# Half-height matrix products, gates spread by DMA and reordered VectorE steps in a convolution, attention and expert kernel

## The chip, the cores and the metric

One core of a Trainium2 chip. The metric is device microseconds of one execution of the whole kernel; the median of three runs of the kernel before is 800.37 us (800.19 to 800.56).

## What is computed

Eight images of 64 channels and 56 x 56 pixels. Each goes through a gated 3x3 convolution on a GroupNorm (32 groups), linear attention and a mixture of eight experts, the last two on LayerNorms over the channels of each pixel ("token"). Cut to what matters:

```python
x = x + conv3x3(gn(x), weight * A_w) * sigmoid(conv3x3(relu(conv3x3(gn(x), se_w1)), se_w2))
t = tokens(x)                                   # (8, 3136, 64)
q, k, v = split_heads(ln(t) @ W_qkv)            # 4 heads of 32
context = softmax(k, over tokens).T @ v         # per head
t = t + (q * scale @ context) @ W_out + b_out
z = ln(t)
probs = softmax(z @ router_w.T); rw, re = top_k(probs, 2); rw /= rw.sum()
out = z
for e in range(8):
    out += combine[:, e] * (gelu(z @ w1[e] + b1[e]) @ w2[e] + b2[e])   # combine: rw at re, else 0
x = image(t + out)
```

## The kernel before

Each engine has a program of its own, ordered by semaphores that are written out by hand. The 3136 pixels of an image lie as two halves of 1568 on the 128 partitions (64 channels each); a half is cut into four chunks of 392 pixels (`CK`), a chunk into four tiles of 98 tokens (`TL`). Three images are in work at once: `body(c, a, m)` does the convolution of image c, the attention of a = c - 1 and the experts of m = c - 2 (three names in all the programs below). Ten such bodies run; the six of them from the third on are a loop of three turns with two bodies each.

TensorE's order in a body is: experts(m, 0) with the transposes of a's normalised tokens and `key_range` between its steps; `keys`; experts(m, 1) with `context` and the folds; experts(m, 2) with `attention_out`; `centre_tokens` of the attention's result; `se_conv` and conv chunks 0 to 3 with the second transposes, the router's `logits` and the sigmoid gates' products between them; experts(m, 3) with `centre_tokens` of c's convolution and `turn_weights`.

What the change touches, by the lines of the profile:

- Normalised tokens are kept as two float16 numbers, high and low, stacked on the partitions: 64 rows high, 64 rows low (`split_tok`, `split1`, `split2`; L462 on GpSimd writes the low part, L561 on ScalarE the high one, L570 copies the transposed ones). A product with high weights and one with low weights, each over all 128 rows, make up one float32-like product.
- Experts, a chunk of 392 pixels and an expert pair p, for both halves h, so eight steps j = 2p + h a chunk: two products of w1 into one of two banks `pz` (L1306), four products of a 0/1 selector with the transposed router weights `combT` into `pb` or `pc[1]`, which spread each expert's weight over its 64 rows (L1313), Gelu on ScalarE from `pz` to `hid` (L612), the product of the two on VectorE (L985, `hg`), and a float32 product of w2 one pair later (L1286, in `second`, which at p = 0 also adds the token itself, L1277, and the biases, L1281).
- Keys: `key_range` (L1138) and VectorE's maxima (L879) give a bound for the softmax. Each group of 392 keys is then multiplied out with tokens as the stationary operand (L1161, two parts) into one of two banks, goes through the exponential (L580) and is summed with the tokens (L1149). `gn_average` (L1060), a small product on which VectorE's GroupNorm chain for c waits (L803), stands behind group 4.
- `gated` (L925) on VectorE multiplies a conv chunk by its sigmoid gate, after the whole `router` (L939 to L962), which is a chain where each step waits for the one ahead. GpSimd adds the residual (L455).
- The LayerNorm of c runs between the steps of experts(m, 3): sums (L835), `guess_root` (L848, L671, L672), twelve small steps of Newton's method on GpSimd for each half of the tokens (`root_rows`, L479 to L482), `scale_rows` (L840). The scalings of the second half stand in experts(0) of the next body.
- SP issues all loads and the shifted copies `xs` (L386) and `zsh` (L394); GpSimd's queue stores the results.

## Time and profile before

The profiled execution took 802.63 us, its span from first to last instruction 801.0 us.

| | busy us | share of the span | instructions |
|---|---|---|---|
| TensorE, products | 664.7 | 83% | 7032 |
| TensorE, weight loads | 410.7 | 51% | 7032 |
| VectorE | 502.2 | 63% | 1178 |
| ScalarE | 428.3 | 53% | 763 |
| GpSimd | 242.7 | 30% | 382 |

The mean granted clock of TensorE is 0.938 of full speed. The DMA queues move 36.70 MB, 46 GB/s over the span. A busy TensorE counts overlapping products once, but the end of each is modelled, so distances between starts are of more use than durations. In the rows below, a line of a timeline is start, duration, engine, line, operation, output <- inputs, shape and count, and in brackets the idle time ahead of it and who ended it.

### The profile page before, as it was taken

The page shows a single profiled execution, that of the slowest core. Times are in us where ns is not written, and L with a number is a line of the kernel's source. Part 1 is how long each engine was busy: PE and PEld are TensorE (multiplying, and loading weights), DVE is VectorE, ACT ScalarE, POOL GpSimd, SP SyncE. Part 2 cuts the span into 40 slices and gives each one's busy share as a digit, 9 for nine tenths or more (in the row PEclk, how much of TensorE's full clock was granted, in tenths as well). Part 3 has the DMA queues.
Part 4 walks back from the last instruction along what each step waited for, and adds up shares of the span by engine and source line. Part 5 has one row for each costly group of instructions (what it writes and reads, how often), then busy time and mean ns, then how long its engine had stood idle before and what let it go on. Part 6 is the DMA issues. An engine that isn't in the chain of part 4 may idle for free.

```text
span 801.0 us, 19055 instructions
## 1 busy us (share of the span) xinstructions
PE 664.7 (83%) x7032; PEld 410.7 (51%) x7032; DVE 502.2 (63%) x1178; ACT 428.3 (53%) x763; POOL 242.7 (30%) x382
## 2 busy tenths in 40 slices
PE   0666695899889987999889986999889988994695
PEld 0444463555546554656546554656546555653342
DVE  6655265766677575765777565865777566455653
ACT  1234454666466546576466546676456556654442
POOL 0142524243252225143342235152343134112000
PEclk9985898899999998899999999999989998996798
DMA  6350204020510131120510141120511100100011
GB/s 176 87 124 1 44 24 105 1 45 2 128 37 13 39 89 44 41 45 4 126 41 12 34 93 39 42 44 6 124 42 22 24 7 1 42 2 0 16 26 41
DMA packets 6532, 36.70 MB, mean 46 GB/s; under 512 B 1248, under 2 KB 1824, under 8 KB 5536
## 3 DMA queue, kind: packets, MB, share of 16 engines
q1 hardware_dynamic: 5152, 28.96, 16.2%
q0 software_dynamic: 1280, 6.42, 3.4%
q8 instruction: 60, 0.98, 0.5%
q14 instruction: 40, 0.33, 0.1%
HBM read 21.19 MB, written 6.42 MB: 34 GB/s over the span
## 4 chain that ended last, share of the span: by engine, by line
PE 52%; DVE 22%; issue 10%; ACT 9%; POOL 4%; DMA 1%; DVEq 0%; ACTq 0%; SPq 0%; POOLq 0%
PE pz L1306 10%; PE py L1286 5%; PE pc L1286 5%; PE pt L1161 4%; PE pc L1149 4%; DVE ss L835 3%; DVE hg L985 3%; PE pc L1313 2%; ACT xc L551 2%; PE pb L1313 2%; PE pt L1076 2%; PE pz L1212 2%; ACT sq L552 2%; PE pt L1252 2%; PE pt L1138 2%
## 5 line engine op out<-in xcount | busy, mean ns | idle before, releaser
L612 ACT ACTIVATE hid<-pz 128x392 f32<-128x392 f32 x256 | 126.1, 499 | 118.0 <-PE pz L1306 116.9
L1306 PE MATMUL pz<-split,w 128*128 128x392 f16 x512 | 135.2, 347 | 33.6 <-DVE hg L985 25.8
L462 POOL TENSOR_TENSOR split_tok<-xln,split_tok 98x512 f16<-98x512 f32 x64 | 78.0, 1244 | 142.0 <-ACT split_tok L561 142.0
L985 DVE TENSOR_TENSOR hg<-pb,hid 128x392 f32<-128x392 f32 x128 | 72.2, 564 | 55.4 <-ACT hid L612 52.4
L443 POOL TENSOR_TENSOR xp<-xf,xp 64x784 f16<-64x784 f32 x30 | 48.1, 1634 | 146.3 <-ACT xp L519 146.3
L985 DVE TENSOR_TENSOR hg<-pc,hid 128x392 f32<-128x392 f32 x128 | 72.2, 564 | 30.7 <-ACT hid L612 29.3
L1306 PEld LDWEIGHTS pz<-split,w 128*128 128x128 f16 x512 | 37.3, 102 | 87.5 <-DVE hg L985 57.1
L1286 PE MATMUL pc<-hg,all 128*64 128x392 f32 x256 | 58.7, 539 | 9.8 <-DVE hg L985 9.8
L455 POOL TENSOR_TENSOR res<-res,cg 128x392 f32<-128x392 f32 x32 | 31.6, 1018 | 109.7 <-DVE cg L925 109.7
L580 ACT ACTIVATE expk<-pt 98x512 f32<-98x512 f32 x64 | 37.4, 597 | 46.1 <-PE pt L1161 46.1
L840 DVE TENSOR_TENSOR xln<-xc,root 98x504 f32<-98x504 f32 x64 | 48.9, 798 | 20.9 <-POOL root L482 20.3
L835 DVE TENSOR_REDUCE ss<-sq 98x8 f32<-98x512 f32 x64 | 42.9, 682 | 26.7 <-ACT sq L552 26.7
L1286 PE MATMUL py<-hg,all 128*64 128x392 f32 x256 | 55.6, 513 | 0.4 <-DVE hg L985 0.4
L561 ACT ACTIVATE split_tok<-xln 98x512 f16<-98x512 f32 x64 | 38.9, 633 | 23.1 <-DVE xln L840 23.1
L470 POOL TENSOR_TENSOR t<-ao,res 128x392 f32<-128x392 f32 x32 | 31.9, 1020 | 58.7 <-ACT ao L588 58.7
L1313 PEld LDWEIGHTS pb<-combT,all 128*128 128x128 f16 x512 | 38.5, 103 | 20.1 <-issue 4.2
L1313 PEld LDWEIGHTS pc<-combT,all 128*128 128x128 f16 x512 | 37.6, 101 | 19.2 <-issue 2.8
L1149 PE MATMUL pc<-expk,xln 98*64 98x128 f32 x512 | 43.2, 291 | 4.3 <-ACT expk L580 3.5
L1115 PE MATMUL pc<-xp,wse 128*32 128x392 f16 x768 | 38.1, 341 | 10.3 <-DVE xp L830 10.3
L1161 PE MATMUL pt<-wk,split 128*98 128x128 f16 x512 | 43.2, 229 | 3.1 <-DVE wk L891 3.0
L1313 PE MATMUL pb<-combT,all 128*128 128x98 f16 x512 | 45.7, 215 | 0.0
L1313 PE MATMUL pc<-combT,all 128*128 128x98 f16 x512 | 44.7, 212 | 0.0
(213 smaller groups left out, 1242.8 us busy)
## 6 DMA issues: line engine op xcount, KB each, us to landing
xf<-in_x SPq DMA_DIRECT2D x14, 784.0 KB, 8.2
res<-in_x SPq DMA_DIRECT2D x16, 392.0 KB, 10.7
out_y<-t POOLq DMA_DIRECT2D x16, 392.0 KB, 4.6
xs<-xp SPq DMA_DIRECT2D x8, 420.5 KB, 3.9
xs<-xp SPq DMA_DIRECT2D x8, 413.2 KB, 5.7
zsh<-zt SPq DMA_DIRECT2D x72, 12.7 KB
all<-in_pack SPq DMA_DIRECT2D x1, 907.5 KB, 10.4
xf<-in_x SPq DMA_DIRECT2D x2, 448.0 KB, 6.4
```

Source lines behind the costliest of these rows:

```text
L443: g.tensor_tensor(lo, xv[:, k * XR:(k + 1) * XR, :], lo, ALU.subtract).then_inc(xlo_ready, 1)
L462: g.tensor_tensor(split_tok[:, t, C:P], xln[:, t, :], split_tok[:, t, 0:C], ALU.subtract).then_inc(done, 1)
L561: s.activation(split_tok[:, t, 0:C], xln[:, t, :], ACT.Copy).then_inc(ln_hi, 1)
L612: s.activation(hid[j % 2][:], pz[j % 2][:, 0:CK], ACT.Gelu, scale=1.0 / (TS * WS)).then_inc(h_act, 1)
L835: v.tensor_reduce(ss[:, k * 2 * NQ:(k + 1) * 2 * NQ], sq[k % 2][:], AX.X, ALU.add).then_inc(ln_ss, 1)
L840: v.tensor_tensor(xln[:, t, 1:C], xc[:, t, 1:C], bc(root[:, t], C - 1), ALU.mult).then_inc(ln_norm, 1)
L985: v.tensor_tensor(hg[j % 4][:], pw[j % 2][:, 0:CK], hid[j % 2][:], ALU.mult).then_inc(hg_ready, 1)
L1149: last = mm(pc[0][q % 2 * C:(q % 2 + 1) * C, 0:HID], xln[:, (ck * NQ + q) * 2 + h, :], expk[n % 3][:, q, :], start=(n == 0 and q < 2), sto ...
L1161: last = mm(pt[n % 2][0:TL, q * HID:(q + 1) * HID], split1[:, n * CK + q * TL:n * CK + (q + 1) * TL], wk16[:, part, :], start=(q == 0 and ...
L1286: last = mm(out_y[h][:, 0:CK], w2_sb[:, p, :], hg[(2 * p + h) % 4][:], start=False, stop=(p == NP - 1), skip_group_check=True)
L1306: last = mm(pz[j % 2][:, 0:CK], w1_16[:, part, p, :], split2[m.par][:, o:o + CK], start=(part == 0), stop=(part == 1))
L1313: last = mm(pw[j % 2][:, q * TL:(q + 1) * TL], sel_sb[:, q, p, :], combT[m.par][:, h, ck * TL:(ck + 1) * TL], start=True, stop=True)
```

## The change

- `split_tok` is laid out as [part, token tile, channel], so that a transpose takes the same part of both halves: rows 0 to 63 are now half 0, rows 64 to 127 half 1, and the high and low parts stand in different columns of `split1` and `split2`.
- Products over 64 rows: w1, `key_range` and the key products use rows 0 to 63 for half 0 and rows 64 to 127 for half 1, in turns, each into a bank of its own. High x high, low x high and high x low are three products; low x low, a part of the old sum, is gone. Attention output, token term and logits use matrices that hold both halves (block diagonal, `m16`, `tokid`, `wr_both`) over all 128 rows.
- Four banks for the experts' first layer and for the keys instead of two; Gelu writes back into its bank; six `hg` buffers; `second` runs two pairs later instead of one.
- The selector products are gone. VectorE adds up the two experts' weights in one more step of the router (`gate_cols`), TensorE transposes them (`turn_gates`, ahead of experts(3)), ScalarE copies them to SBUF (`copy_gates`), and SP stores them to HBM and loads them back with each row read for 64 partitions: eight loads of two DMAs for an image (`load_gates`) into four slots. VectorE multiplies by `gates`.
- `gated` 0 to 3 stand inside the router, after 14, 15, 20 and all of its steps.
- The LayerNorm steps in experts(3) stand later: scalings at steps 5 and 6 instead of 4 and 5, the sum of the last chunk at 7, the second guess after the experts.
- The key shift is copied in two places, by VectorE and ScalarE. The loop is unrolled into ten bodies. SP loads the next image at the end of a body and the residual within the next. `gn_average` stands in the keys after the sums of four groups (ck = 1) and the products of the last pair.

```diff
-                            last = nc.tensor.transpose(dst[:, o:o + TL], split_tok[:, (k * NQ + q) * 2 + h, :],
+                            last = nc.tensor.transpose(dst[:, o:o + TL],
+                                                       split_tok[:, part, t:t + 2, :].rearrange("p t c -> p (t c)"),
                                                        ident16[0:TL, 0:TL])
...
+            def load_gates(m, ck, pair):
+                sp.wait_ge(gate_stored, (m.n + 1) * 16)
+                wait(sp, hg_ready, (m.n * NCK + ck - 2) * 2 * NP + 4 * pair + 4)
+                slot = ck % 2 * 2 + pair
+                for e in range(2):
+                    rows = gates_hbm[e].rearrange("(x k n) -> x k n", x=2 * NP, k=NCK)[4 * pair:4 * pair + 4, ck, :]
+                    sp.dma_start(gates[slot][e * C:(e + 1) * C, :, :], rows.unsqueeze(0).to_broadcast([C, 4, CK])
+                                 ).then_inc(gates_loaded[slot], 16)
...
+            def body(c, a, m, coming):
+                if m is not None:
+                    load_gates(m, 2, 0)
+                    load_gates(m, 2, 1)
...
+                        load_residual(c)
+                        pair_rows(c)
+                if m is not None:
+                    load_gates(m, 3, 0)
+                    load_gates(m, 3, 1)
+                if c is not None:
+                    shift_taps(c)
+                if coming is not None:
+                    load_image(coming)
+                if a is not None:
+                    store_gates(a)
+                    for ck in range(2):
+                        for pair in range(2):
+                            load_gates(a, ck, pair)
...
+                    s.activation(ph[j % 4][:, 0:CK], ph[j % 4][:, 0:CK], ACT.Gelu,
+                                 scale=1.0 / (TS * WS)).then_inc(h_act, 1)
...
+                gated_if(0)
                 step(v.tensor_reduce(k2, oh2[:], AX.X, ALU.max))
+                gated_if(1)
                 step(v.tensor_tensor(oh2[:], oh2[:], bc(k2, E), ALU.is_equal))
...
+                step(v.tensor_tensor(gate_cols.rearrange("p e n t -> p t n e"), oh1[:].rearrange(split_e, e=2),
+                                     oh2[:].rearrange(split_e, e=2), ALU.add))
                 step(v.tensor_tensor(lg[:], oh1[:], oh2[:], ALU.add))
+                gated_if(2)
...
-                               4: when(c, scale_rows, c, 0),
-                               5: when(c, lambda: (scale_rows(c, 1), ln_sum(L, 2))),
-                               6: when(c, lambda: (ln_sum(L, 3), guess_root(c, 1)))})
+                               5: when(c, lambda: (ln_sum(L, 2), scale_rows(c, 0))),
+                               6: when(c, scale_rows, c, 1),
+                               7: when(c, lambda: ln_sum(L, 3))})
+                if c is not None:
+                    guess_root(c, 1)
...
+                for ck in range(NCK):
+                    add_chunk(2 * ck)
+                    add_chunk(2 * ck + 1)
+                    if ck + 2 < NCK:
+                        products_high(ck + 2)
+                        products_low(ck + 2)
+                    if ck in between:
+                        between[ck]()
...
+                        for n, (part, w) in enumerate(((0, 0), (1, 0), (0, 1))):
+                            o = part * HALF + ck * CK
+                            for h in range(2):
+                                last = mm(ph[p % 2 * 2 + h][:, 0:CK], w1_16[half(h), w, p, :],
+                                          split2[m.par][half(h), o:o + CK], start=(n == 0), stop=(n == 2))
...
-                    for q in range(NQ):
-                        last = mm(pw[j % 2][:, q * TL:(q + 1) * TL], sel_sb[:, q, p, :],
-                                  combT[m.par][:, h, ck * TL:(ck + 1) * TL], start=True, stop=True)
...
+                if a is not None:
+                    turn_gates(a)
```

## Rows read from the trace of the kernel before

**Rows 1.** Stretches: from:to, length, engines' busy us, PE clock, DMA share, GB/s.

```profile
140.00:675.73 535.73, 484.77 (x5263) 298.62 (x5263) 361.17 (x835) 318.72 (x573) 184.71 (x285) 0.97 0.19 43
408.45:498.85 90.40, 79.78 (x879) 49.56 (x878) 60.73 (x140) 53.74 (x96) 31.13 (x50) 0.99 0.22 48
757.66:801.00 43.34, 32.59 (x298) 16.49 (x296) 19.90 (x37) 15.92 (x32) 2.16 (x4) 0.95 0.16 38
```

**Rows 2.** Timeline of TensorE, at a turn of the loop.

```profile
498.85 0.52 PE L1094 MATMUL pt<-all,split_tok 98*128 98x98 f16 x8 [2.78 <-issue]
```

**Rows 3.** Timeline of TensorE inside experts(2).

```profile
447.83 0.34 PE L1313 MATMUL pc<-combT,all 128*128 128x98 f16 x4
448.09 0.88 PE L1286 MATMUL py<-hg,all 128*64 128x392 f32 x4
448.90 0.51 PE L1306 MATMUL pz<-split,w 128*128 128x392 f16 x2
449.25 0.34 PE L1313 MATMUL pb<-combT,all 128*128 128x98 f16 x4
449.42 0.49 PE L1306 MATMUL pz<-split,w 128*128 128x392 f16 x2
```

**Rows 4.** Groups by line, TensorE: count, busy us, mean ns, idle ahead.

```profile
L1306 PE MATMUL pz<-split,w 128*128 128x392 f16 x512 | 135.2, 347 | 33.6 <-DVE hg L985 25.8 <-DVE cg L925 7.8
L1313 PE MATMUL pb<-combT,all 128*128 128x98 f16 x512 | 45.7, 215 | 0.0
```

**Rows 5.** Timeline of TensorE, a convolution chunk on half-width tiles.

```profile
471.57 2.18 PE L1212 MATMUL pz<-xp,wc 128*64 128x392 f16 x24
```

**Rows 6.** Timeline of TensorE in the keys.

```profile
424.30 0.65 PE L1161 MATMUL pt<-wk,split 128*98 128x128 f16 x8
424.88 0.66 PE L1149 MATMUL pc<-expk,xln 98*64 98x128 f32 x8
...
427.80 0.38 PE L1060 MATMUL pc<-gn_mv,conv_all 128*128 128x2 f32 x2
```

**Rows 7.** Timelines of VectorE and TensorE where the router ends.

```profile
389.29 0.42 DVE L959 TENSOR_TENSOR lg<-oh 98x256 f32<-98x256 f32 x1
...
390.82 0.56 DVE L925 SCALAR_TENSOR_TENSOR cg<-pb,gate_sb 128x392 f32<-128x392 f32 x1
...
392.00 0.50 PE L1306 MATMUL pz<-split,w 128*128 128x392 f16 x2 [1.30 <-DVE cg L925]
```

**Rows 8.** Timelines of VectorE and GpSimd, LayerNorm in experts(3) and experts(0).

```profile
405.65 0.17 DVE L672 TENSOR_SCALAR root<-rt 98x16 int32<-98x16 int32 x1
...
409.20 0.22 POOL L482 TENSOR_TENSOR root<-root,rt 98x16 f32<-98x16 f32 x1
...
410.99 0.67 DVE L840 TENSOR_TENSOR xln<-xc,root 98x504 f32<-98x504 f32 x1
```

**Rows 9.** Timeline of VectorE, GroupNorm's chain and the product behind it.

```profile
428.22 0.16 DVE L803 COPY gn_s<-pc 128x2 f32<-128x2 f32 x1 [1.00 <-PE pc L1060]
...
433.48 0.57 DVE L985 TENSOR_TENSOR hg<-pb,hid 128x392 f32<-128x392 f32 x1
```

**Rows 10.** Timeline of TensorE, where the first convolution starts.

```profile
455.48 2.20 PE L1115 MATMUL pc<-xp,wse 128*32 128x392 f16 x48
```

**Rows 11.** TensorE after its idle time in experts(3), and the stretch behind.

```profile
407.11 1.41 PE L1286 MATMUL pc<-hg,all 128*64 128x392 f32 x4 [1.57 <-DVE hg L985]
...
408.00:409.00 1.00, 1.00 (x9) 0.55 (x8) 0.44 (x1) 0.00 (x0) 0.77 (x4) 0.50 0.00 0
```

**Rows 12.** DMA engines while full, and a copy's time to landing.

```profile
386.00:391.00 5.00, 4.08 (x42) 2.07 (x40) 4.66 (x12) 1.12 (x4) 0.00 (x0) 1.00 1.06 225
...
xs<-xp SPq DMA_DIRECT2D x8, 413.2 KB, 5.7
```

**Rows 13.** Timeline of VectorE, the last router and the last sum.

```profile
746.26 0.42 DVE L959 TENSOR_TENSOR lg<-oh 98x256 f32<-98x256 f32 x1
...
792.45 0.57 DVE L971 SCALAR_TENSOR_TENSOR t<-pc,t 128x392 f32<-128x392 f32 x1 [0.98 <-PE pc L1286]
```

More of the change, by code:

```diff
@@ L107, in image, with pipeline @@
     return Img(k, k % 2, k // 2) if 0 <= k < B else None
[L110 to L117 removed]
+def pipeline(body):
+    for it in range(-1, B + 1):
         body(image(it + 1), image(it), image(it - 1))
@@ L413, in _ @@
             sp.dma_start(conv_all[:], conv_pack).then_inc(conv_loaded, 16)
-            pipeline(sp, body)
+            for it in range(-1, B + 1):
+                body(image(it + 1), image(it), image(it - 1), image(it + 2))
         @block.gpsimd
@@ L506, in body @@
                     store(m)
-            pipeline(pool, body)
+            pipeline(body)
         @block.scalar
@@ L1204, in fold_out @@
                 pe.wait_ge(a_done, a.n + 1)
-                mm(pt[0][:, 0:C], a1_sb[:], wout_sb, start=True, stop=True).then_inc(m_mm, 1)
+                flat = wout_pad[:].rearrange("p k c -> p (k c)")
+                for h in range(2):
+                    last = mm(pt[0][half(h), 0:P], a1_sb[:, half(h)], flat[:, (1 - h) * C:(3 - h) * C],
+                              start=True, stop=True)
+                last.then_inc(m_mm, 1)
             def conv(c, ck, between={}):
@@ new lines, in experts @@
+                for p in range(NP):
+                    if 2 * p in between:
+                        between[2 * p]()
+                    if m is not None:
+                        if ck > 0 or p >= 2:
+                            pe.wait_ge(hg_ready, ((m.n * NCK + ck) * NP + p - 1) * 2)
+                        for n, (part, w) in enumerate(((0, 0), (1, 0), (0, 1))):
+                            o = part * HALF + ck * CK
+                            for h in range(2):
+                                last = mm(ph[p % 2 * 2 + h][:, 0:CK], w1_16[half(h), w, p, :],
+                                          split2[m.par][half(h), o:o + CK], start=(n == 0), stop=(n == 2))
+                                if n == 2:
+                                    last.then_inc(h_mm, 1)
+                    if 2 * p + 1 in between:
+                        between[2 * p + 1]()
+                    if m is not None and p >= 2:
+                        second(m, ck, p - 2)
+                    elif m is not None and before is not None:
+                        second(m, before, p + 2)
```

309 lines of the change are left out of this document (164 added, 145 removed).

## The prediction

> **What bounds the kernel now.** I read the table of stretches first, cut at the six starts of one loop body [rows 1]: six periods between 140.00 and 675.73 us, 89.3 us each on average, with the first image ahead of them and the drain of the last two behind. In the period shown in the middle TensorE is busy for 79.78 of 90.40 us, VectorE 60.73, ScalarE 53.74, the DMA engines 0.22 of theirs: TensorE sets the pace. This one is one of the two that end on the loop's jump, with 2.78 us of "issue" there [rows 2]; it is 1.1 us over the average, so I put the two jumps at 2.2 us and a period without one at 88.9. Then the timeline of TensorE inside a period, for what its time is made of, and last the timelines of the other engines at the places where TensorE idles, to see what is late next once it has less to do.
>
> **TensorE's work, by kind.** A pair of full-array products of L1306 takes 0.35 us to the next start, four selector products of L1313 take 0.17 us, and an expert pair of L1286 takes 0.81 us from start to start [rows 3]. Going from full array to half-width tiles costs a little: L1313 to L1286 is 0.26 instead of 0.17 us.
> Removed: the selector products, 32 groups an image (L1313 has 512 instructions in each of two banks, 1024 over 8 images, 4 to a group [rows 4]): 32 x 0.17 = 5.4 us.
> L1306: 64 products an image become 96 of 64 rows, in pairs on the two halves of the array. If a pair runs at once, that is 48 slots for 64: -16 x 0.165 = -2.6 us. No row shows half-height tiles. The nearest are half-width ones: 24 products of the convolution in about 2.1 us, 0.088 us each, where a full one of 392 columns takes 0.165 [rows 5]. So one end of the price is the full overlap, the other none: 96 slots, +5.3 us. I take the overlap, since that row is nearest. The Trainium skill (TensorE: Matmul & The Clock Gate, Part 3) says that products on different row groups run at once, but gives four of them a speedup of 3.07, not 4; by that a pair would take 1.30 times one product, L1306 would save 0.3 us instead of 2.6 and the sum below would be -6.2. No run here shows half-height tiles yet; the half-width row says 1.07.
> Keys: 64 products at 0.073 us (8 in 0.58 [rows 6]) become 96 half-height ones, -1.2 us with overlap, +2.3 without; the eight range products save 0.65 us or nothing.
> Added: attention output goes from 16 half-width to 12 full products (+0.4 us), the token term of `second` from half-width to full (+0.6), two transposes of the gates (some 0.4; eight f32 products take 0.6 in rows 6, and half or twice that bounds it). Sum with overlap: -5.4 -2.6 -1.9 +1.4 = -8.5 us an image.
>
> **What of that reaches the end.** Nothing like all of it, as TensorE then waits for others. I follow one period on the marks of the trace, from the logits on.
> *Router and gated products.* VectorE does the gated products after the whole router now: the router's sum of both experts starts at 389.29, the first gated product at 390.82, TensorE's experts(3) at 392.00 after 1.30 us of waiting for it [rows 7]. Changed: two gated products (0.48 us each) stand inside the router, their inputs are there, and `gate_cols` (0.43) comes ahead of the sum: 389.29 + 0.96 + 0.43 = 390.7. Only then can TensorE transpose the gates (`turn_gates` stands before experts(3) in its queue, so a wait for the router takes the place of that for the gated products): experts(3) starts at about 391.3, 0.7 us earlier. ScalarE copies the gates after its last sigmoid and reloads its Gelu table behind that copy, also about 0.7 us earlier than now.
> *Later LayerNorm.* VectorE's second guess ends at 405.82, GpSimd's twelve steps on it at 409.42, and `scale_rows(2)` stands at 410.99 behind experts' products [rows 8]. In the new order `scale_rows(0)` still waits for GpSimd's first root (guess 0.6 us earlier than now), then come two sums, two scalings and the last three products, and the second guess ends near 404.85: root at 408.45, `scale_rows(2)` at 408.5, 2.5 us earlier. Up to there TensorE has spare time, so its own saving of about 4 us in experts(3) and experts(0) buys nothing more.
> *Keys.* Ranges, the maximum (its copy now on VectorE and ScalarE both) and the exponentials follow 1.4 us earlier, the exponentials only 0.6, as the Exp table now loads behind ScalarE's copy. `gn_average` is put after four chunks and the products of a fourth pair; I get 427.1 for its 427.80 [rows 6], so VectorE's GroupNorm chain, which waits for it [rows 9], starts 0.8 us earlier, and the first expert product of chunk 1 stands at 432.75 instead of 433.48 [rows 9]. The gain so far is given back to 0.75 us.
> *Experts 1 and 2.* Here TensorE is the bound. With four banks in place of two, and 6.1 instead of 7.9 us a chunk (now 4 x (0.70 + 0.34 + 0.81) + 0.5 for the token and bias terms; then 4 x (0.50 + 0.81) + 0.5 and 0.4 for the changes of tile), chunk 1 is held by ScalarE's four image splits and ends 3.0 us early, chunk 2 gives 1.6 more: `se_conv` starts at 450.9 instead of 455.48 [rows 10].
> *Convolutions.* The second LayerNorm and the router hang on the attention sum, not on TensorE; nothing more there.
> So a period is 4.6 us shorter at full clock. Against that stands the clock: TensorE idles 1.57 us in experts(3), and just after the granted clock is 0.50, the lower of its two levels, 1.2 GHz; an expert pair then takes 1.41 us for 0.88 [rows 3, 11]. With less to do it idles more in experts(3) and experts(0), and a drop there can last into the keys. The bound from below is 0; from above, all TensorE work on the path in experts(0) (some 3 us) and the first 2 us of the keys takes 1.8 times its time: 4 us. I take 1.5, nearer to the one drop that the rows show.
>
> **Gates by DMA.** An image stores 100 KB and loads 16 x 401 KB = 6.4 MB. VectorE waits for it, with everything behind it. While loads from HBM keep the engines full they move 225 GB/s, and a DMA of 413.2 KB issued behind one of the same size lands 5.7 us after its issue [rows 12]. So one pair of loads (803 KB) takes 3.6 us, and a single pair lands some 6 us after its issue. No row shows one 25 KB region read 64 times in rows of 1.6 KB. In the steady state the copy is ready at 391.75, the store lands by 396.5 and the first pair by 403, needed at 406.6; the rest are issued a whole chunk ahead, 29 us of transfers in 85. Seventeen more issues on SP's queue (about 0.55 us each) stand behind waits that are over by the time `pair_rows` and `shift_taps` are due. Cover gone, each us of lateness of the first pair costs one us a period.
>
> **Ends of the run.** Unrolling takes the jump's 2.2 us. The first image: gated products before the router's end, -1.5; longer weight preparation, +1. The last period without GroupNorm lets the saving of experts 1 and 2 and the keys through: -5. The drain now takes 757.66 to 793.0 for four chunks, 8.8 us each [rows 1, 13]. There the gates are on the path: the last router's sum starts at 746.26 [rows 13], so the copied gates leave at about 747.9, are stored by 751 and the first pair is there at about 757.4; seven pairs more at 3.6 us end at 782.4 (chunks of 6.1 us would end a little sooner), and products, last expert pair and sum take 3.4 us: 785.8 instead of 793.0, -7.2.
> Sum: six periods x (4.6 - 1.5) = 18.6; + 2.2 + 0.5 + 5 + 7.2 = 33.5 us off the span of 801.0, so 767.5. The profiled run took 802.63 us in all, the median of the runs is 800.37, 0.6 below that span: 767.
>
> **Rivals.**
> *A, all of it.* The clock holds, as in all but some 3 us of a period now: 6 x 1.5 = 9 us more off, and experts 1 lets its whole saving through (1 us a period, if the image splits fall behind the products): 15 us, 752.
> *B, the clock.* It stays low from experts(3) to the keys in each period: the other bound, 4 us for 1.5, 6 x 2.5 = 15 us: 782. For it: the rows above. Against: the idle spans are broken by transposes and ranges. The Trainium skill would go further (same page, HAM oscillation: idle gaps that come back in a loop put the clock to half at every turn of it); the trace agrees with its one drop a period in rows 11, and shows none at the shorter gaps.
> *C, late gates.* The same 25 KB is read 64 times over; at half the rate the steady state still holds (first pair at 406.6, its due time), but the drain's seven pairs take 25 us more: 792. At a quarter of it 6.4 MB take 114 us a period and everything turns slower by far; no row speaks for that.
> *D, no overlap (slower).* If two 64-row products don't run together, the first layer costs 5.3 instead of saving 2.6, the keys 2.3 instead of saving 1.2, and nothing is saved in the ranges: 12 us over the forecast's work, of which chunk 1, chunk 2 and the keys, about 7 us, lie where TensorE is the bound. A period is 88.9 - 3.1 + 7 = 92.8 us: 801 + 6 x 3.9 - 2 - 4 = 818. It decides from the point where a pair takes over 1.7 times one product. The nearest row, half-width tiles at 1.07 times, speaks against it.
>
> **How the numbers follow.** A measurement of this kernel can tell about 0.2% from no change. Forecast 767, its own range 758 to 776: chance 0.40. A 0.18, B 0.20, C 0.08 (one in four of it slower), D 0.10, and 0.04 for small losses that just cancel the gain, half of it within 0.2%. So faster 0.86, the same 0.02, slower 0.12. The range leaves out the fast third of A, D, and the slow end of C: 748 to 798.
>
> **What would show it.** Right: no L1313 groups; pairs of products on the two halves that start together and about 0.5 us for six; `turn_gates` waiting for the router; TensorE idle in experts(3) and experts(0) with `scale_rows` behind GpSimd's root; GroupNorm's chain behind `gn_average`; periods of 84 to 87 us; VectorE waiting for gates in the drain only. Wrong: six products in 1 us; waits for the gates inside the periods; a granted clock of 0.50 for more than 6 us a period; a wait of `gated` for its sigmoid inside the router.

## The result and the profile after

The changed kernel takes 794.97 us (median, 794.26 to 797.25), the kernel before 800.46 us beside it: ratio 0.9943, 95% interval 0.9921 to 0.9965. So it is faster by 0.6%, where 4% were forecast. The profiled execution took 797.25 us with a span of 795.4 us, 27.9 us more than the span the forecast came to (801.0 - 33.5 = 767.5). Two of the six runs of e5, in the table of experiments, took 816.9 us at a lower granted clock and are left out of its time.

| | before | after |
|---|---|---|
| TensorE products, busy us | 664.7 | 612.7 |
| TensorE instructions | 7032 | 6520 |
| VectorE busy us | 502.2 | 512.5 |
| ScalarE busy us | 428.3 | 422.0 |
| bytes by DMA, MB | 36.70 | 88.09 |
| mean granted clock | 0.938 | 0.899 |

I cut both runs at the starts of `se_conv`, which give six periods in each. In the kernel before they sum to 532.41 us (102.07 to 634.48), in the changed one to 532.38 us. **The whole steady part gained nothing.** The gain lies in what follows the last of these marks (166.5 us before, 157.3 after), less 3.7 us that the first image lost (the mark of the second image is at 105.73 instead of 102.07). The table of stretches of the changed kernel, cut like that, columns as in [rows 1]; the last two periods and the line that sums all six:

```profile
461.02:547.79 86.77, 72.36 (x814) 40.30 (x813) 61.13 (x140) 52.24 (x99) 30.87 (x46) 0.96 0.56 125
547.79:638.11 90.32, 76.10 (x816) 42.37 (x815) 61.40 (x140) 52.35 (x99) 30.84 (x46) 0.91 0.54 120
sum 532.38, PE 443.30 PEld 246.92 DVE 364.54 ACT 310.59 POOL 184.16; mean PE 73.88 PEld 41.15 DVE 60.76 ACT 51.77 POOL 30.69
```

TensorE is busy for 73.9 us a period, some 6 less than before, and the mean granted clock in the two periods shown is 0.96 and 0.91. In the middle period of [rows 1] it was 0.99; over all six it was 0.97 before and is 0.92 after.

**The work went as forecast.** There are no groups of selector products any more, and the row pairs overlap. In the timeline of TensorE, the products of w1 for the two halves start at the same time, and the next pair 0.17 us behind, which is what one full-array product of 392 columns takes in [rows 3] (two in 0.35):

```profile
488.68 0.34 PE L1415 MATMUL pb<-split,w 64*128 64x392 f16 x1 [0.37 <-DVE cg L993]
488.69 0.34 PE L1415 MATMUL pc<-split,w 64*128 64x392 f16 x1
488.86 0.33 PE L1415 MATMUL pb<-split,w 64*128 64x392 f16 x1
488.86 0.33 PE L1415 MATMUL pc<-split,w 64*128 64x392 f16 x1
```

By the estimate that I had weighed from a figure of the Trainium skill (TensorE: Matmul & The Clock Gate, Part 3: four row tiles, of 32 rows, 3.07 times as fast) a pair would have taken 1.30 times one product. It takes 1.0 times here, and the measurement decides.

**The router.** This is VectorE in the same steps of a router in the steady part (first two lines) and in the last router, where no convolution runs beside it (last two):

```profile
483.13 1.58 DVE L1033 SCALAR_TENSOR_TENSOR oh<-oh,top 98x256 f32<-98x256 f32 x2
...
486.77 1.38 DVE L1042 TENSOR_TENSOR comb<-lg,comb 98x512 f16<-98x512 f32 x1
...
744.64 0.88 DVE L1033 SCALAR_TENSOR_TENSOR oh<-oh,top 98x256 f32<-98x256 f32 x2
...
747.10 0.69 DVE L1042 TENSOR_TENSOR comb<-lg,comb 98x512 f16<-98x512 f32 x1
```

The two steps of L1033 take 1.58 instead of 0.88 us, L1042 takes 1.38 instead of 0.69; in the kernel before, where nothing ran beside them, the sum of [rows 7] and its neighbours took the short times. GpSimd's residual adds now fall on them:

```profile
481.79 2.18 POOL L502 TENSOR_TENSOR res<-res,cg 128x392 f32<-128x392 f32 x2 [9.14 <-DVE cg L993]
486.48 1.12 POOL L502 TENSOR_TENSOR res<-res,cg 128x392 f32<-128x392 f32 x1 [2.51 <-DVE cg L993]
```

and TensorE waits for the router ahead of the gate transposes:

```profile
485.40 0.39 PE L1359 MATMUL pt<-all,lg 98*128 98x98 f32 x2 [1.07 <-DVE lg L1036]
...
486.32 1.99 PE L1162 MATMUL pt<-all,res 128*98 128x128 f32 x16
```

`centre_tokens` starts 11.97 us behind the logits, to the hundredth as before, and the first expert product 11.37 us behind them, where it was 11.28.

**The key ranges.** TensorE with the first, second and last range (L1224), the work between them and the key shift (L1262), then VectorE in the same stretch:

```profile
502.57 0.34 PE L1224 MATMUL pt<-split,wk 64*128 64x392 f16 x2 [1.37 <-ACT split L617]
506.12 0.51 PE L1224 MATMUL pt<-split,wk 64*128 64x392 f16 x2 [3.20 <-DVE kmax L947]
506.40 1.21 PE L1415 MATMUL pz<-split,w 64*128 64x392 f16 x6
...
509.29 1.54 PE L1396 MATMUL py<-hg,all 128*64 128x392 f32 x4
...
513.03 0.34 PE L1224 MATMUL pt<-split,wk 64*128 64x392 f16 x2 [0.72 <-DVE kmax L947]
...
517.11 0.24 PE L1262 MATMUL pc<-nd,ones 128*65 128x128 bf16 x1
```

```profile
502.80 0.68 DVE L908 TENSOR_TENSOR xln<-xc,root 98x504 f32<-98x504 f32 x1 [1.54 <-POOL root L529]
...
504.94 1.03 DVE L947 TENSOR_REDUCE kmax<-pt 128x1 f32<-128x392 f32 x2
```

The second range needs the bank that VectorE's maximum frees, and that maximum stands in VectorE's queue behind the scaling of the second half of the tokens, which waits for GpSimd's root. TensorE idles 1.37 and 3.20 us, and then everything runs at half speed: six products of w1 in 1.21 instead of 0.67 us, four of w2 in 1.54 instead of 0.88. The granted clock in 1 us of that idle time, in 1 us behind it, and in 1 us of a second slow stretch that follows the context product (next fence):

```profile
504.02:505.02 1.00, 0.00 (x0) 0.00 (x0) 1.00 (x3) 0.62 (x2) 0.67 (x1) 0.75 0.66 122
507.02:508.02 1.00, 1.00 (x11) 0.49 (x8) 0.65 (x2) 0.41 (x1) 0.71 (x2) 0.50 0.45 100
619.00:620.00 1.00, 1.00 (x4) 0.33 (x3) 0.70 (x3) 1.00 (x3) 1.00 (x2) 0.50 0.00 0
```

```profile
616.61 0.49 PE L1287 MATMUL pt<-wv_sum,g_sb 128*128 128x129 f32 x2 [2.23 <-DVE g_sb L964]
...
617.56 1.16 PE L1415 MATMUL pz<-split,w 64*128 64x392 f16 x6 [0.46 <-DVE hg L1068]
...
620.37 1.54 PE L1396 MATMUL pc<-hg,all 128*64 128x392 f32 x4
```

There TensorE had waited 2.23 us for `g_sb`, which VectorE copies only after GroupNorm's chain and scaling. The scaling L908 at 502.80 answers to L840 in [rows 8]. The slow stretch behind the ranges comes in each of the six periods, the one behind the context in four of them; the two without it are the short ones, of 86.8 and 87.0 us. The list of waits of TensorE over the six periods (total us, times, longest) has both waits at its top:

```profile
PE pt L1224 <- DVE kmax L947: 23.5, 12, 3.3
PE pt L1287 <- DVE g_sb L964: 13.4, 6, 2.2
PE pc L1235 <- ACT xc L632: 7.5, 6, 1.2
```

In the kernel before VectorE's maxima cost TensorE 3.6 us in the whole run.

**The drain.** VectorE's products with the gates wait for the DMA here and nowhere else, four times and 4.8 us together; the last line answers to the last of [rows 13]:

```profile
769.14 1.04 DVE L1068 TENSOR_TENSOR hg<-pz,gates 128x392 f32<-128x392 f32 x2 [1.18 <-DMA gates<-gates_hbm]
...
772.86 1.04 DVE L1068 TENSOR_TENSOR hg<-pz,gates 128x392 f32<-128x392 f32 x2 [1.51 <-DMA gates<-gates_hbm]
...
776.56 1.04 DVE L1068 TENSOR_TENSOR hg<-pz,gates 128x392 f32<-128x392 f32 x2 [1.25 <-DMA gates<-gates_hbm]
...
783.45 1.04 DVE L1068 TENSOR_TENSOR hg<-pz,gates 128x392 f32<-128x392 f32 x2 [0.84 <-DMA gates<-gates_hbm]
...
786.97 0.57 DVE L1052 SCALAR_TENSOR_TENSOR t<-pc,t 128x392 f32<-128x392 f32 x1 [0.98 <-PE pc L1396]
```

### The profile page after: what moved, and what is told of

It reads as the page before. It is cut to its first block, busy times and chain, and to the rows that moved or that the text cites. A ratio compares the mean times of both kernels' runs of the same rounds, so it can differ in the third digit from the quotient of the medians.

```text
span 795.4 us, 16394 instructions
## 1 busy us (share of the span) xinstructions
PE 612.7 (77%) x6520; PEld 342.5 (43%) x6520; DVE 512.5 (64%) x1190; ACT 422.0 (53%) x777; POOL 245.5 (31%) x382
## 2 busy tenths in 40 slices
DMA packets 43500, 88.09 MB, mean 111 GB/s; under 512 B 5600, under 2 KB 38944, under 8 KB 42528
## 4 chain that ended last, share of the span: by engine, by line
PE 45%; DVE 26%; ACT 11%; POOL 8%; issue 7%; DMA 3%; SPq 0%; DVEq 0%; ACTq 0%; POOLq 0%
PE py L1396 5%; PE pc L1202 5%; DVE hg L1068 4%; PE pz L1415 3%; PE pc L1396 3%; PE pz L1310 3%; DVE kmax L947 3%; PE pc L1235 3%; DVE xln L908 3%; ACT split L617 2%; PE pt L1162 2%; PE pb L1415 2%; PE pt L1339 2%; PE pt L1241 2%; PE pc L1180 2%
## 5 line engine op out<-in xcount | busy, mean ns | idle before, releaser
L1068 DVE TENSOR_TENSOR hg<-pz,gates 128x392 f32<-128x392 f32 x128 | 69.7, 560 | 40.3 <-ACT pz L672 35.3
L672 ACT ACTIVATE pz<-pz 128x392 f32<-128x392 f32 x128 | 60.1, 487 | 55.0 <-PE pz L1415 54.8
L908 DVE TENSOR_TENSOR xln<-xc,root 98x504 f32<-98x504 f32 x64 | 48.9, 798 | 23.9 <-POOL root L529 23.6
L1415 PE MATMUL pz<-split,w 64*128 64x392 f16 x384 | 50.2, 372 | 12.4 <-DVE hg L1068 12.2
L1068 DVE TENSOR_TENSOR hg<-pb,gates 128x392 f32<-128x392 f32 x64 | 35.8, 559 | 18.6 <-ACT pb L672 18.5
L672 ACT ACTIVATE pb<-pb 128x392 f32<-128x392 f32 x64 | 31.1, 486 | 31.4 <-PE pc L1415 31.3
L1415 PE MATMUL pb<-split,w 64*128 64x392 f16 x192 | 45.9, 349 | 2.3 <-DVE cg L993 2.3
L1224 PE MATMUL pt<-split,wk 64*128 64x392 f16 x64 | 13.3, 406 | 42.3 <-DVE kmax L947 32.6
L1415 PE MATMUL pc<-split,w 64*128 64x392 f16 x192 | 45.8, 349 | 0.0
L1235 PE MATMUL pc<-xc,xln 98*64 98x128 f32 x512 | 37.1, 297 | 9.5 <-ACT xc L632 9.5
L947 DVE TENSOR_REDUCE kmax<-pt 128x1 f32<-128x392 f32 x64 | 33.1, 559 | 15.3 <-PE pt L1224 15.3
L1310 PE MATMUL pz<-xp,wc 128*64 128x392 f16 x384 | 39.3, 335 | 0.0
```

The lines of the kernel that those rows point to most:

```text
L672: s.activation(ph[j % 4][:, 0:CK], ph[j % 4][:, 0:CK], ACT.Gelu, scale=1.0 / (TS * WS)).then_inc(h_act, 1)
L908: v.tensor_tensor(xln[:, t, 1:C], xc[:, t, 1:C], bc(root[:, t], C - 1), ALU.mult).then_inc(ln_norm, 1)
L947: v.tensor_reduce(kmax[:, n:n + 1], pt[i % 2][:, 0:CK], AX.X, ALU.max).then_inc(k_red, 1)
L1068: v.tensor_tensor(hg[hg_of(m, ck, j)][:], ph[j % 4][:, 0:CK], gates[slot][:, j % 4, :], ALU.mult).then_inc(hg_ready, 1)
L1235: last = mm(pc[0][q % 2 * C:(q % 2 + 1) * C, 0:HID], xln[:, (ck * NQ + q) * 2 + h, :], expk[n % 4][:, q, :], start=(n == 0 and q < 2), sto ...
L1310: last = mm(pconv[ck][h * C:(h + 1) * C, 0:CK], w, src[:, r:r + CROWS, tap % 3:tap % 3 + W], start=(n == 0), stop=(n == PASSES - 1))
```

## Experiments

In all runs the kernel before was timed beside them. "Period" is the mean of the six periods, from each run's profile; the clock is that of the profile.

| run | us | ratio to before (95%) | period | clock |
|---|---|---|---|---|
| kernel before | 800.46 | 1 | 88.74 | 0.938 |
| changed kernel | 794.97 | 0.9943 (0.9921 to 0.9965) | 88.73 | 0.899 |
| e6, before written out | 793.37 | 0.9907 (0.9886 to 0.9927) | 87.05 | 0.940 |
| e3, gated after | 808.48 | 1.0097 (1.0077 to 1.0117) | 90.44 | 0.888 |
| e4, maximum first | 795.32 | 0.9936 (0.9918 to 0.9954) | 88.69 | 0.896 |
| e5, LayerNorm early | 793.86 | 0.9913 (0.9879 to 0.9948) | 88.25 | 0.894 |
| e1, ranges filled | 788.84 | 0.9848 (0.9828 to 0.9868) | 87.96 | 0.922 |
| e9, keys filled | 784.60 | 0.9783 (0.9747 to 0.9819) | 86.60 | 0.924 |
| e2, both filled | 768.11 | 0.9588 (0.9561 to 0.9615) | 84.33 | 0.961 |
| e10, e2 with gated after | 774.70 | 0.9673 (0.9638 to 0.9708) | 85.49 | 0.957 |
| e7, gn_average early | 772.35 | 0.9646 (0.9619 to 0.9673) | 85.24 | 0.917 |
| e8, both filled, gn_average early | 756.54 | 0.9444 (0.9418 to 0.9471) | 83.15 | 0.957 |
| e11, e8 and statistics first | 752.81 | 0.9398 (0.9366 to 0.9431) | 82.19 | 0.955 |
| e12, e11 and maximum first | 751.11 | 0.9382 (0.9350 to 0.9414) | 82.25 | 0.952 |

### The loop written out alone (e6)

```diff
-    with eng.Fori(0, B // 2 - 1) as r:
-        body(Img(r * 2 + 2, 0, r + 1), Img(r * 2 + 1, 1, r), Img(r * 2, 0, r))
-        body(Img(r * 2 + 3, 1, r + 1), Img(r * 2 + 2, 0, r + 1), Img(r * 2 + 1, 1, r))
-    for it in (B - 1, B):
+    for it in range(1, B + 1):
```

> The kernel before with its loop of three turns written out as six bodies and nothing else. Forecast on record: the two jumps inside the steady part cost 2.2 us together, so 800.4 becomes 798.2. Rival: what the jump costs is the same as what a longer straight program costs in its place, or is hidden: within 0.5 us of 800.4. Third: a period is no longer shifted by the jumps against the clock's drops, and the time moves by some 3 us either way with the granted clock of single periods.

It gives 6 to 7 us, and the six periods 10.1 (522.31 for 532.41 us); the first image takes 2.4 us longer from the first `se_conv` to the second, so not all of that is left. None of the three came out. Of the 10.1 us, 6.1 lie in the two periods that hold a jump (91.74 and 90.34 us before, 88.07 and 87.91 in e6), more than the 4.9 us of "issue" there. Another 3.6 lie in the two periods behind them, where the kernel before had 3.4 and 6.8 us at the clock of 0.50 and e6 has none; whether that part is the jumps' doing was not tried. Without jumps a period is 86.6 us, or 87.9 to 88.1 with one slow stretch:

```profile
365.43:452.02 86.59, 79.00 (x878) 48.66 (x877) 60.01 (x139) 52.48 (x97) 30.41 (x46) 1.00 0.23 50
452.02:539.93 87.91, 80.41 (x878) 49.26 (x877) 59.97 (x139) 52.48 (x97) 30.43 (x46) 0.98 0.22 49
```

So the rest of the change, as it stands, brings nothing over the written-out loop (0.9943 against 0.9907).

### Work in TensorE's idle time (e1, e9, e2)

```diff
+            def keep_busy(bank, times):
+                for _ in range(times):
+                    mm(bank[:, 400:512], ident16, ident16[:, 0:112], start=True, stop=True, skip_group_check=True)
...
+                if ck < 2:
+                    wait(pe, ct_done, a.n)
+                    keep_busy(py, (24, 56)[ck])
                 pe.wait_ge(split_done, a.n * 2 * NCK + max(ck + 1, 2))
...
+                keep_busy(pc[0], 20)
                 for ck in range(NCK):
                     add_chunk(2 * ck)
...
+                keep_busy(pt[0], 40)
                 pe.wait_ge(g_done, a.n + 1)
```

e1 has the first of these three places, e9 the other two, e2 all. The added products are no part of what is computed, and nothing reads them.

> The changed kernel with 24 and 56 extra small products (128 rows and columns, 112 columns streamed, result never read) on TensorE ahead of the first and the second key range of each image, where TensorE idles 1.37 and 3.2 us and after which the granted clock shows 0.50 for some 6 us. Theory 1, the clock: what the idle time costs is mostly the slow stretch behind it. Then the clock stays at 1.00 there, the products between the second and the third range take half the time, the third range and the key shift come about 2 us earlier, and a period is 1.5 to 2 us shorter, so 795 becomes some 782 to 786. Theory 2, the wait: the maxima on VectorE set the pace whatever the clock. Then the clock stays up too, but the key shift moves by less than 0.5 us and the time stays at 793 to 796. Theory 3, given back: the shift comes 2 us earlier, but the GroupNorm chain (g_sb and context) does not, and the time stays at 793 to 796 as well.

At the ranges the clock stays at 1.00, but the period falls by 0.8 us only, as slow stretches stand at the keys and in experts(1). Stretches of e1, one in experts(1) and one across the context of an earlier period (columns as in [rows 1]):

```profile
523.00:527.00 4.00, 4.00 (x24) 1.55 (x22) 1.99 (x4) 2.47 (x5) 4.00 (x4) 0.50 0.24 49
435.22:439.22 4.00, 3.37 (x22) 1.67 (x24) 3.27 (x9) 4.00 (x7) 3.04 (x2) 0.60 0.00 0
```

The 788.84 us lie between the first theory (782 to 786) and the other two (793 to 796): part of what the ranges gain is handed over, and lost behind the next wait.

> Only the two fillings of the keys (20 small products ahead of the first sum, 40 ahead of the context), the key ranges left as in the changed kernel with their 3.2 us of idle time and the slow stretch behind it. Both fillings together gave 768.1, the one at the ranges alone 788.8, the changed kernel 795.0. If the two slow stretches are separate losses, this one is worth 788.8 - 768.1 = 20.7 us by itself: 774. If the loss at the ranges counts only where the other is gone, this gives 774 to 780. If the slow stretch in experts(1) is a late effect of the idle time at the ranges, it stays here, and the time is over 785.

It brings 10.4 us, half to two thirds of what the first two theories said; the slow stretch behind the ranges stays and is paid for now. That in experts(1) is gone, so it was no late effect of the ranges.

> The run with filled key ranges (788.84 us) and two more fillings: 20 small products ahead of the first sum of the keys (TensorE idles 1.25 us there) and 40 ahead of the context product (2.2 us), after which the granted clock still showed 0.50 for some 4 and 6 us in the periods of 88.7 us and 4 and 4 us in those of 87.1. Theory clock: the first four pairs of products of experts(1) run at half clock on the path, 2 to 3 us a period; with the clock held a period is 85 us and the time 774 to 778. Theory hand-over: chunk 1 is held by ScalarE's image splits and VectorE's order, not by TensorE; then the clock holds and the time stays within 1.5 us of 788.8. Third: TensorE's sum of work over a longer stretch sets the clock, the drops move to other places, and the time stays as well, with a mean granted clock near 0.92.

Both together bring 26.9 us, more than 6.1 and 10.4. The clock is 1.00 through these periods, each of 84.43 us:

```profile
441.48:525.91 84.43, 77.30 (x955) 46.31 (x955) 61.15 (x140) 52.23 (x99) 30.88 (x46) 1.00 0.58 129
525.91:610.34 84.43, 77.30 (x955) 46.32 (x954) 61.25 (x140) 52.24 (x99) 30.89 (x46) 1.00 0.58 128
```

The added products cost TensorE 7.6 us of busy time a period (45.4 us in six) and the kernel is about 3.5% faster for them. So the theory of the clock is the one that holds, by more than its 774 to 778: the half speed behind the waits costs 4.3 us a period (88.73 - 84.43). The wait at the context alone, with TensorE kept at 2.4 GHz through it, costs 1.4 (e8 below).

### The wait taken away instead of filled (e7, e8)

```diff
-                    keys(a, lambda: finish(m, 0), {1: when(c, gn_average, c)} if c is not None else {})
+                    keys(a, lambda: finish(m, 0), {0: when(c, gn_average, c)} if c is not None else {})
```

> The changed kernel with gn_average one place earlier in the keys, behind the sums of two groups and the products of the third pair instead of the sums of four and the products of the fourth pair. VectorE's statistics are ready about 1.5 us before TensorE comes to it now. Theory given back (on record: the gain ahead of the keys is lost at GroupNorm's chain, which waits for this product): chain, scaling, context and the first expert product of chunk 1 come 1.5 us earlier, and so the end of the period: 6 to 9 us less in all, 786 to 789. Rival: what follows the context is held by ScalarE's splits or by the clock at 0.50 there, and less than 0.5 us a period comes through: 792 to 796.

It is 22.6 us faster, about three times what the wait itself explained. The wait for `g_sb` falls from 2.2 to 0.4 us, so the slow stretch behind it goes too, and the periods behind the first are of 85.3 to 85.5 us. What is left of the lower clock is the stretch at the ranges:

```profile
443.76:529.09 85.33, 72.39 (x814) 40.29 (x813) 61.08 (x140) 52.13 (x99) 30.88 (x46) 0.96 0.56 127
```

> Everything that shortened the time so far together: filled key ranges (24 and 56 small products), gn_average one place earlier, 20 small products ahead of the first sum of the keys and 8 ahead of the context, whose wait should now be some 0.7 us. If clock and GroupNorm chain are two separate losses, they add up: 788.8 - 9 - (what the two further fillings bring, 0 to 12): 768 to 780. If they are one and the same loss (the slow stretch behind the context comes from that wait), the time is that of the better one alone, 784 to 788.

e8 has e7's edit and the fillings of e2, with 8 products instead of 40 ahead of the context. It takes 756.54 us, less than its first theory had: clock and GroupNorm chain add up as far as they are two losses. With the clock held in both, the earlier product is worth 84.43 - 83.06 = 1.4 us a period, which is what the first theory of e7 had; the other 2 us of e7 were the clock.

### The gated products behind the router (e3, e10)

```diff
-                gated_if(0)
                 step(v.tensor_reduce(k2, oh2[:], AX.X, ALU.max))
-                gated_if(1)
...
-                gated_if(2)
...
-                gated_if(3)
+                for ck in range(NCK):
+                    gated_if(ck)
```

> The changed kernel with its four gated products behind the whole router again, as before the change. Forecast on record: the placing inside the router starts experts(3) 0.7 us earlier a period, so putting it back costs 0.7 x 7 = 5 us: 800. Theory contention: VectorE's later router steps (1.58, 0.59, 1.38 us where the last image, with no GpSimd work beside it, shows 0.88, 0.59, 0.69) are slowed by GpSimd's residual adds, which the placing put beside them; then they fall back to 0.88 and 0.69 here, the router ends about 1.7 us earlier, the four products of 0.48 follow it, TensorE's wait of 1.07 us ahead of the gate transposes goes, and the start of centre_tokens moves by 0.3 us at most: 794 to 797.

> All fillings (the kernel of 768.1 us) with the four gated products behind the whole router. Without fillings this undoing cost 13.5 us (808.5 against 795.0). By the trace of that run centre_tokens starts 0.67 us later behind the logits (12.64 against 11.97 us), and a new stretch at 0.50 of the clock of some 4 us shows in experts(3). Theory placing: with the clock held the undoing costs 0.67 us a period and the same in the first image, 5 us: 773. Theory clock: the new slow stretch in experts(3) stands where nothing is filled, so it comes again: 780.

In e3 the router's steps are short again, as the theory of contention said:

```profile
579.71 0.88 DVE L1031 SCALAR_TENSOR_TENSOR oh<-oh,top 98x256 f32<-98x256 f32 x2
...
582.18 0.69 DVE L1039 TENSOR_TENSOR comb<-lg,comb 98x512 f16<-98x512 f32 x1
```

but the products that follow hold TensorE longer than the contention had, and behind that wait the clock falls in experts(3), where the 16 products of `centre_tokens` take 3.03 instead of 1.99 us:

```profile
583.88 0.67 PE L1413 MATMUL pz<-split,w 64*128 64x392 f16 x6 [1.52 <-DVE cg L993]
...
584.70 3.03 PE L1160 MATMUL pt<-all,res 128*98 128x128 f32 x16
```

So the contention is real and the conclusion from it was wrong: undoing the placing costs 13.5 us, and with the fillings in 6.6. Against 768.11 and a period of 84.43 the steady period of e10 is 85.21: the placing is worth 0.8 us a period, near the forecast 0.7. The other 6.9 of the 13.5 us went with the fillings. In e3 the clock falls to 0.50 in experts(3) in four of the six periods, in e10 in the first alone, though nothing is filled there; why it holds there was not tried.

### LayerNorm's old places, the maximum first (e5, e4)

```diff
-                               5: when(c, lambda: (ln_sum(L, 2), scale_rows(c, 0))),
-                               6: when(c, scale_rows, c, 1),
-                               7: when(c, lambda: ln_sum(L, 3))})
-                if c is not None:
-                    guess_root(c, 1)
+                               4: when(c, scale_rows, c, 0),
+                               5: when(c, lambda: (scale_rows(c, 1), ln_sum(L, 2))),
+                               6: when(c, lambda: (ln_sum(L, 3), guess_root(c, 1)))})
```

> The changed kernel with the LayerNorm steps inside experts(3) in their old places (scalings at steps 4 and 5, last sum and second guess at step 6, split copies one step earlier). Forecast on record: the later places bring scale_rows(2) 1.8 us forward, measured from the start of centre_tokens; so 1.8 us a period more, 805. By the trace of the changed kernel the place brings 0.7 us (16.48 against 17.14 us behind the start of centre_tokens in the periods at full clock): 799. Rival: VectorE and GpSimd are idle for over 1.5 us around the second root in either order, so the place is worth nothing: 794 to 796.

ScalarE's split copies move one step earlier with them. The time does not move (793.9 for 795.0 us). GpSimd's second root is ready 16.45 us behind the start of `centre_tokens` in both orders, so the later place does not bring it forward. `scale_rows(2)` does stand later in e5, at 18.47 instead of 16.48 us, but for another reason: VectorE is held by an expert product, for which TensorE runs at half speed after idle times of 1.88 and 1.70 us in experts(3). These are that work of TensorE, and VectorE:

```profile
497.80 1.16 PE L1412 MATMUL pz<-split,w 64*128 64x392 f16 x6
...
499.51 0.57 DVE L1067 TENSOR_TENSOR hg<-pz,gates 128x392 f32<-128x392 f32 x1 [1.79 <-ACT pz L672]
500.00 0.67 DVE L907 TENSOR_TENSOR xln<-xc,root 98x504 f32<-98x504 f32 x1
```

In e5 one slow stretch of 13 to 14 us lies from experts(3) across the ranges and there is none in experts(1); in the changed kernel they are apart. The order moves the loss and leaves about its sum. What it is worth with the clock held was not tried.

```diff
-                between = {1: when(a, lambda: scale_rows(a, 2)), 2: when(a, lambda: scale_rows(a, 3))}
-                for i in range(NCK):
+                between = {1: when(a, lambda: (key_range(a, range(0, 2)), scale_rows(a, 2))),
+                           2: when(a, lambda: scale_rows(a, 3))}
+                for i in range(1, NCK):
```

> The changed kernel with the maxima of the first key range (two of 0.5 us) ahead of the scaling of the third chunk on VectorE instead of behind the fourth. Theory order: the second range then waits for about 1.5 us instead of 3.2, TensorE does the following products earlier and at full clock, against up to 1 us more until the second half of the tokens is scaled: 1 to 1.5 us a period shorter, 785 to 790. Theory root chain: the second half of the tokens (GpSimd's root, scaling, split, transposes, ranges three and four) is what ends last; then the 1 us stands on that path and the time is 0 to 0.8 us a period longer: 795 to 800, even if the clock stays up.

No change (795.32). The wait ahead of the second range falls from 3.2 to 1.2 us, and slow stretches still stand at the ranges and in experts(1), in all six periods; the last four are of 88.75 us each.

### A faster version (e11, e12)

In e8 VectorE waits 2.10 us for the key shift and only then does its seven statistics, for which TensorE's average waits (two lines of VectorE, one of TensorE):

```profile
488.10 0.28 DVE L959 CAST wk<-pc 1x128 f16<-1x128 f32 x1 [2.10 <-PE pc L1270]
488.30 3.76 DVE L856 BATCH_NORM_STATS2 gn_st<-xf 128x6 f32<-128x448 f32 x7
...
492.50 0.38 PE L1151 MATMUL pc<-gn_mv,conv_all 128*128 128x2 f32 x2 [0.23 <-DVE gn_mv L862]
```

```diff
+                if c is not None:
+                    for k in range(3):
+                        gn_stat(c, k)
                 dve.wait_ge(nd_mm, a.n + 1)
-                v.tensor_copy(wk16[0:1, 1, :], pc[0][0:1, 2 * HID:3 * HID]).then_inc(nd_done, 1)
+                for row in (0, C):
+                    v.tensor_copy(wk16[row:row + 1, 1, :], pc[0][row:row + 1, 2 * HID:3 * HID]).then_inc(nd_done, 1)
```

Not shown here: in e11 ScalarE's copy of the key shift goes, and so do the 20 products ahead of the first sum. e12 adds the edit of e4, with 16 instead of 56 products ahead of the second range.

> The best kernel so far (756.54 us: filled ranges, gn_average one place earlier) with three of the seven GroupNorm statistics on VectorE moved into the 2.1 us in which it waits for the key shift, the second copy of the key shift on VectorE instead of ScalarE (whose Exp table, 1.28 us, then loads ahead of the wait), and no filling ahead of the first sum. Theory chain: statistics, gn_average, scaling and g_sb are the path through the keys; they come 1.6 us earlier, until TensorE's own 7 us of key products and sums bind: 0.8 to 1.2 us a period, 748 to 752. Rival: ScalarE's exponentials or TensorE's order bind at once: within 1 us of 756.5. Rival clock: without the 20 products the idle time there brings the slow stretch back: 765.

> The kernel of the run before (e11) with the maxima of the first range ahead of the scaling of the third chunk on VectorE, and 16 small products ahead of the second range instead of 56. Without fillings this order gave no change (795.3 against 795.0), with a slow stretch at the ranges in both. Theory order, now that the clock is held: the second half of the tokens comes 0.5 to 1 us later and stands on the path to the last range, 0 to 1 us a period more than e11. Theory range: TensorE comes 2 us earlier through experts(0), 0.5 to 1 us a period less than e11.

e11 takes 3.7 us off e8 and 0.8 us a period (82.28 for 83.06 in the steady ones), the low end of what its chain theory said, though 20 products fewer are in it too. e12 has steady periods of 82.06 us; its time is not told apart from e11's. Both are 6% faster than the kernel before and over 5% faster than the changed one. A period of e12:

```profile
430.70:512.76 82.06, 72.84 (x863) 41.76 (x862) 61.37 (x141) 51.77 (x98) 30.89 (x46) 1.00 0.61 132
```

## Why the prediction was wrong

I made the difference of 27.9 us up from the traces. For the state at full clock I compare the period of e6 without a slow stretch (86.59) with that of e2 (84.43), in three parts:

| part of a period | forecast | clock held | changed kernel |
|---|---|---|---|
| `se_conv` to `centre_tokens` | -0.7 | 0.0 | 0.0 |
| to `gn_average` | 0.0 | +1.0 | +3.7 |
| to the next `se_conv` | -3.9 | -3.2 | -1.6 |
| sum | -4.6 | -2.2 | +2.1 |

| term | forecast | measured | us late |
|---|---|---|---|
| loop written out (e6) | -2.2 | -10.1 | -7.9 |
| six periods at full clock | -27.6 | -13.0 | +14.6 |
| clock in them, over that of e6 | +9 | +23.0 | +14.0 |
| first image | -0.5 | +3.7 | +4.2 |
| last period and drain | -12.2 | -9.2 | +3.0 |
| sum | | | +27.9 |

The clock's row is (88.73 - 84.43) x 6 = 25.8 less e6's own (87.05 - 86.59) x 6 = 2.8. The fillings of e2 are in its 84.43, so the second row is if anything too small a gain.

- **TensorE's work** held. Without the added products e2 has TensorE busy for 68.9 us a period, e6 for 78.7: some 10 us less, where 8.5 was forecast. Rival D is refuted by the pairs above.
- **"I take 1.5"** for the clock is one of the two terms that failed most: 4.3 us a period (3.8 more than e6 loses), where 4 was my upper bound. The other, of the same size, is the gain at full clock (next four points). I had priced one drop in experts(3) to the keys and none behind the context. The bound's factor of 1.8 isn't in the rows that I named (1.41 for 0.88 is 1.6), but the changed kernel has it (1.21 for 0.67). Rival B, that the clock stays low, came true in size, 14.0 us late for its 15, but not in place: the slow stretches stand behind the ranges and behind the context, and experts(3) has none after the first period. It makes up half of the miss. The rule named with it (the Trainium skill, TensorE: Matmul & The Clock Gate, HAM oscillation: gaps that come back in a loop cost the clock at each turn) is borne out: in each of the six periods 0.50 follows the wait at the ranges. The "one drop a period" that I read from the kernel before was one row; its second period (188.91 to 275.65) has no drop.
- **"Ranges, the maximum ... and the exponentials follow 1.4 us earlier"** failed. `scale_rows(2)` came where I had put it, 16.48 us behind `centre_tokens` (16.46 by the forecast's own times). But most of the 1.8 us that I counted for it against [rows 8] (18.30) came with the low clock of that period: at full clock the kernel before has 17.14 us, e6 16.90. And I didn't follow the ranges through TensorE's queue. There the second one waits for a maximum that stands behind two scalings, and the key shift behind two expert pairs and 16 key products, so that VectorE waits 2.10 us for it.
- **"0.7 us earlier" for experts(3)** failed by GpSimd's adds beside the router's last steps, which the sum leaves out. They lengthen VectorE's L1029 and L1033 by 0.9 us ahead of `gate_cols`, and experts(3) starts 0.1 us later, not 0.7 earlier.
- **"The gain so far is given back" at `gn_average`** was right in kind, and too small in price: with the clock held `gn_average` comes 1.0 us later instead of 0.7 earlier, and the wait behind it, 2.2 us at the context, also takes the clock with it.
- **Experts 1 and 2** gained 3.2 us for 3.9 forecast with the clock held.
- **The jumps** were priced by how far a period with a jump lies over the average, 1.1 us; that average holds both jumps and the drops of the clock. Writing the loop out took off 10.1 us, of which 6.1 in the two periods with a jump.
- **Gates by DMA** did as forecast: no wait in the steady part, the drain bound by them. Rival C did not come. The last period gained 4.0 us for 5, the drain 5.2 for 7.2.
- **The first image** lost 3.7 us instead of gaining 0.5. e6 loses 2.1 us there as well, at a mean granted clock of 0.74 against 0.80 before; which of the written-out program's parts does it was not tried.

That e2 takes 768 us, near the 767 of the forecast, is chance: too little for the jumps and too much for the rest cancel there.

## What to carry to other kernels

- Work taken off an engine that sets the pace turns into waits, and TensorE's two costliest waits here (1.4 and 3.2 us at the ranges, 2.2 at the context) were paid twice: once themselves, and once as half speed behind them. Before such a change, list where TensorE will wait, and price the stretch behind each wait at either level of the clock, from rows at both.
- A small product on which another engine's chain waits belongs where its input is ready; one place in the queue was worth 22 us here, more than the whole change. Where a wait can't be removed, products without use that keep the clock can cost less than the half speed: 7.6 us of TensorE's busy time a period bought 4.3 here.
- Test the parts of a mixed change one by one: the loop written out gave as much as the whole change, and an edit that seemed to do nothing (the LayerNorm order) had only moved a loss.

## What the runs showed of the hardware

- Two products of 64 rows on the two halves of TensorE's array take the time of one: pairs of 392 columns start 0.17 us apart.
- VectorE's steps with two operands in SBUF are held up by GpSimd's adds: L1042 starts at 486.77, GpSimd's add on 486.48 runs for 1.12 us, and L1042 ends at 488.15, within 0.15 us of that add's end and its usual 0.69. The cast L1041 ahead of it, with one operand, keeps its 0.42 us beside the same add. This agrees with the Trainium skill (SBUF — State Buffer, two separate sides: of a VectorE step with two SBUF inputs and a GpSimd step the first keeps the shared ports for the whole instruction).
- One 98 KB region of HBM, each row read for 64 partitions, gave 51 MB more traffic with no wait for it in the steady part; a load of 392 KB landed 7.1 us (median) after its issue.
- The two loop jumps showed 4.9 us of waiting; with the loop written out their two periods are 6.1 us shorter, and all six 10.1, at a clock that falls less often.
